# A transformer megakernel: the feed-forward's second bias moves from one-row matmuls on TensorE to a broadcast row added by VectorE

### What does this kernel compute?

```python
for i in range(NL):                      # NL = 6, D = 128, DFF = 512
    ... self attention, added to x; cross attention, added to x ...
    xn = _adaln(x, noise_emb, n3_w[i], n3_b[i])
    h = gelu(xn @ f1_w[i].T + f1_b[i])
    x = x + (h @ f2_w[i].T + f2_b[i])    # f2_b[i]: 128 numbers
```

### What was edited?

The bias row is loaded into all 128 partitions. VectorE adds it to all of `z_sb` at the start of the feed-forward's block, waits for that add, and goes on as before. The one-row matmuls are gone; TensorE signals once for four tiles, with the last matmul of the fourth.

```diff
-    brow = sb(top, "brow", [1, 2 * D])
+    brow = sb(top, "brow", [P, D])
...
                     for c in range(FC):
-                        pe.matmul(o, hT[:, c, t * P:(t + 1) * P], w2[:, c * D:(c + 1) * D], start=(c == 0), stop=False)
-                    pe.matmul(o, ones_row[0:1, :], b2, start=False, stop=True).then_inc(down_made, 1)
+                        mm = pe.matmul(o, hT[:, c, t * P:(t + 1) * P], w2[:, c * D:(c + 1) * D], start=(c == 0), stop=(c == FC - 1))
+                    if t % 4 == 3:
+                        mm.then_inc(down_made, 1)
...
             def _(dve):
+                dve.tensor_tensor(z[:, :, :], z[:, :, :], b2[:, :].unsqueeze(1).to_broadcast([P, TILES, D]), ALU.add).then_inc(mod_step, 1)
+                dve.wait_ge(mod_step, 1)
                 for k in range(2):
-                    dve.wait_ge(down_made, 4 * (k + 1))
+                    dve.wait_ge(down_made, k + 1)
...
-                        loads=((W[:, WLATE:], T["layers"][l, :, WLATE:]), (brow[0:1, 0:D], T["f2_b"][l])))
+                        loads=((W[:, WLATE:], T["layers"][l, :, WLATE:]), (brow[:, :], T["f2_b"][l].to_broadcast([P, D]))))
...
-            feed_forward(w("f1"), w("f1b"), w("f2"), brow[0:1, 0:D], hid, z_sb,
+            feed_forward(w("f1"), w("f1b"), w("f2"), brow, hid, z_sb,
```

### What does the profiler show before the change?

The page is one execution under the profiler, slowest core; times in us unless marked ns, Lnnn a source line. Parts: engine busy times, 40 slices in busy tenths (PEclk is TensorE's granted clock), DMA queues, the critical chain, the costliest instruction groups (busy, mean ns, idle before and its releaser), DMA issues. The chain is left out here.

```text
span 4557.0 us, 87878 instructions
## 1 busy us (share of the span) xinstructions
PE 3659.8 (80%) x33692; PEld 1702.2 (37%) x33692; DVE 3081.5 (68%) x6261; ACT 2521.8 (55%) x3319; POOL 762.1 (17%) x736
## 2 busy tenths in 40 slices
PE   5999999967966886688866887778866888668879
PEld 2555555533623223332233323332232323332236
DVE  4666666654257994689746994689846895579921
ACT  3555555525243773457733774457834776437733
POOL 2434343330013001210013000130013000130000
PEclk9999999978978997899978998899978999789989
DMA  2000000012023221232123220242223221232201
GB/s 56 1 14 5 10 5 1 1 40 89 27 66 82 51 46 52 64 65 47 30 73 81 48 46 24 67 89 46 38 64 76 48 53 26 67 83 50 46 23 31
DMA packets 208528, 208.57 MB, mean 46 GB/s; under 512 B 29438, under 2 KB 179034, under 8 KB 206938
## 3 DMA queue, kind: packets, MB, share of 16 engines
q1 hardware_dynamic: 208090, 202.69, 18.8%
HBM read 137.55 MB, written 64.18 MB: 44 GB/s over the span
## 5 line engine op out<-in xcount | busy, mean ns | idle before, releaser
L1254 ACT ACTIVATE probs<-psum 128x1024 f32<-128x1024 f32 x1472 | 1496.2, 1026 | 377.0 <-PE psum L1130 359.9
L1269 DVE TENSOR_REDUCE mp<-psum 128x1 f32<-128x400 f32 (+1 forms) x3072 | 1601.1, 570 | 125.4 <-PE psum L1100 124.4
L1143 PE MATMUL psum<-probs,v_ctx 128*9 128x256 f32 (+1 forms) x9984 | 773.9, 383 | 0.0
L1100 PE MATMUL psum<-kst,qst 57*128 57x400 bf16 (+1 forms) x3072 | 523.5, 337 | 294.3 <-DVE mp L1269 232.0
L1130 PE MATMUL psum<-qst,kst 57*128 57x256 bf16 (+1 forms) x5888 | 589.8, 279 | 2.2 <-ACT v_ctx L1223 2.2
L812 DVE TENSOR_REDUCE mp<-psum 128x2 f32<-128x928 f32 (+1 forms) x256 | 287.5, 1123 | 304.9 <-PE psum L631 304.3
L324 POOL TENSOR_SCALAR rstd<-mv 128x2 f32<-128x2 f32 x84 | 19.0, 226 | 2650.9 <-DVE mv L350 2650.4
L1130 PEld LDWEIGHTS psum<-qst,kst 57*128 57x128 bf16 (+1 forms) x5888 | 177.0, 96 | 603.5 <-issue 553.0
L1282 DVE TENSOR_REDUCE nm<-psum 128x2 bf16<-128x512 f32 x448 | 289.9, 693 | 163.2 <-PE psum L1107 152.0
L760 ACT ACTIVATE probs<-psum 128x1024 f32<-128x1024 f32 (+1 forms) x256 | 248.3, 970 | 162.3 <-PE psum L657 156.3
L1100 PEld LDWEIGHTS psum<-kst,qst 57*128 57x128 bf16 x3072 | 150.6, 93 | 497.3 <-DVE mp L1269 341.5
(11 more groups left out here) (199 smaller groups left out, 4661.9 us busy)
## 6 DMA issues: line engine op xcount, KB each, us to landing
kst<-k_ctx_parts SPq DMA_DIRECT2D x192, 200.1 KB
kst<-k_ctx_parts SPq DMA_DIRECT2D x192, 100.1 KB
qst<-q_parts SPq DMA_DIRECT2D x224, 56.0 KB
kst<-k_self_parts SPq DMA_DIRECT2D x192, 56.0 KB
qst<-q_ctx_parts SPq DMA_DIRECT2D x192, 56.0 KB
kst<-k_ctx_parts SPq DMA_DIRECT2D x192, 50.0 KB
l_moe_w<-in_L_w SPq DMA_DIRECT2D x32, 256.0 KB, 2.7
W<-in_layers SPq DMA_DIRECT2D x7, 1155.0 KB
```

The lines of the kernel that those rows point to most:

```text
L1100: mm = pe.matmul(psum[:, bank(n + hh), 0:cut[c + 1] - cut[c]], qst[rows, r, j, qt * P:(qt + 1) * P], kst[rows, r, j, cut[c]:cut[c + 1]], s ...
L1143: mm = pe.matmul(psum[VW * c:VW * c + VC, AB, 0:S], v[0:n, b, t, 4 * quad + c, :], probs[0:n, m % NP, (2 * hh + j) * S:(2 * hh + j + 1) * ...
L1254: act.activation(probs[0:n, s % NP, :], psum[0:n, slot(("step", s)):slot(("step", s)) + 2, :].rearrange("p a n -> p (a n)"), ACT.Exp, scal ...
L1269: dve.tensor_reduce(mp[:, u % 2, 2 * j + qt, hh, c:c + 1], psum[:, bank(n + hh), 0:cut[c + 1] - cut[c]], op=ALU.max, axis=AX.X).then_inc(m ...
```

### How fast was the old version?

| | |
|---|---|
| three executions | 4542.05 to 4559.59 us, median 4548.95 |
| the profiled execution | 4558.77 us, of which the span from first to last instruction is 4557.0 |
| TensorE, matmul (PE) | 80% of the span busy |
| TensorE, weight load (PEld) | 37% |
| VectorE (DVE) | 68% |
| ScalarE (ACT) | 55% |
| GpSimd (POOL) | 17% |
| mean granted TensorE clock | 0.921 |

### Did it help?

The kernel now needs 0.52% less time.

The changed kernel took 4527.49 us (median of 6, 4519.66 to 4533.20) beside 4547.96 (6) for the kernel before: ratio 0.9948, 95% interval 0.9931 to 0.9966. Timed again beside 18 executions of the kernel before, it stood at 0.9942 (0.9924 to 0.9960). The forecast was 4521 us, a ratio of 0.9938, and a gain of 28.0 us; the two comparisons say 24 and 26 us, with 28 inside both intervals. The bound of 22.7 us, past which the prediction called a gain faster, lies inside both intervals as well (they reach down to 15 and 18 us), so on which side of it the gain lies is not decided.

What follows compares the result with a forecast made beforehand. TensorE alone was taken to set the time of the feed-forward's down projection. Its stretch falls from 11.98 to 7.31 us, 4.67 a layer, 28.0 in six, with add and load costing nothing: 4548.95 - 28.0 = 4521 us, range 4509 to 4540.

Steps and rivals of the forecast that it cites:

- gain of 28.0 us: Feed-forward down projection: 11.98 us before, 7.31 after, so 4.67 us a layer and 28.0 us in six.
- bound of 22.7 us: Whole kernel: about 0.5% of its time, what a measurement can tell from no change; the forecast lay just past it.
- that row: Expert's down projection, the same work without a bias: 64 passes, 7.31 us from first start to last end.
- sum of pieces: Bias matmuls in the down projection: counting only the 0.41 us slot of each gives 3.3 us a layer, 19.7 in all.

### What carries over to other kernels?

Count a small matmul from start to start and include its neighbours: between full matmuls a partial one cost 0.60 us, two thirds of it for changing the number of rows, and padding it with zeros to 128 rows brought back 17 of the 28 us with a few lines. Partial matmuls that stand side by side pay for the change once, not each. If the trace holds the same loop without the part to be removed, take the forecast from that row rather than from a sum of pieces. A bias that a vector engine can add while it waits is free, but only at the head of the block.

### What did the hardware show that was not expected?

- A float32 matmul with 1 or with 64 rows between matmuls with 128 rows costs 0.60 us; with 128 rows 0.22 us. Each change of the number of rows costs 0.19 us: the next weight load starts with its own matmul and not 0.11 us ahead of it, though it is no longer than the others (0.18 to 0.19 us). Inside a group of 16 passes with 8 rows the passes are 0.11 us apart.
- A DMA that reads one row of 512 bytes 128 times runs at 40 to 46 GB/s, with two tenths of 16 engines busy; the same bytes from 128 different rows ran at 119 to 204 GB/s. The issue of one such load, behind a load of 514 KB, took between 0.33 and 1.85 us in the two traces of the changed kernel; why it varies is not known.
